# Gated cross-attention block: the prologue's loads, splits and turns in another order

### Which function is being tuned?

```python
def attention(q, k, v, Wq, Wk, Wv, Wd):          # q = layernorm(x), k = v = ctx
    queries = rope((q @ Wq.T).reshape(B, Sq, 32, 128).transpose(0, 2, 1, 3))
    keys    = rope((k @ Wk.T).reshape(B, Skv, 8, 128).transpose(0, 2, 1, 3))
    values  =      (v @ Wv.T).reshape(B, Skv, 8, 128).transpose(0, 2, 1, 3)
    keys, values = repeat(keys, 4, axis=1), repeat(values, 4, axis=1)
    scores = einsum("bhqd,bhkd->bhqk", queries, keys) * 128 ** -0.5
    attn = softmax(where(causal, scores, lowest))
    return einsum("bhqk,bhkd->bhqd", attn, values).reshape(B, Sq, 4096) @ Wd.T

x = x + tanh(g_xattn) * attention(layernorm(x), ctx, ctx, Wq, Wk, Wv, Wd)
x = x + tanh(g_ffn) * quantised_gated_ffn(layernorm(x))
```

### Which lines change?

The key weights of a block are asked for ahead of the store of an earlier block, token tiles 4 to 7 and most of the tables go to the end of the queue, and the constants come in parts with semaphores of their own: the identity, the keys' part of the rotary table, the rest. On TensorE the fourth tile is turned before the last key block in place of after it. ScalarE, GpSimd and VectorE get their prologue lists in an order to match; all four late tiles are normalised ahead of the first unit, and in that unit the first rotary product stands ahead of the low parts of the last two tiles.

```diff
@@ SyncE
             load_kv(1, whole, kv_in[1])
+            load_kv(2, whole, kv_in[2])
+            load_kv(3, whole, kv_in[3])
+            store_kv(0)
             load_x(0)
-            load_kv(2, whole, kv_in[2])
             load_x(1)
-            store_kv(0)
-            load_kv(3, whole, kv_in[3])
+            load_kv(4, whole, kv_in[4])
+            store_kv(1)
             load_x(2)
-            store_kv(1)
             load_x(3)
-            load_kv(4, whole, kv_in[4])
-            sp.dma_start(cst[:, :], consts).then_inc(cst_in, 16)
+            rope, rope_in = (v[:, C_ROPE:C_MASK].rearrange("p (a n) -> p a n", a=3) for v in (cst, consts))
+            sp.dma_start(cst[:, C_ID:C_ID + P], consts[:, C_ID:C_ID + P]).then_inc(id_in, 16)
+            sp.dma_start(rope[:, :, 0:KEYS], rope_in[:, :, 0:KEYS]).then_inc(kc_in, 16)
+            load_kv(5, whole, kv_in[5])
+            store_kv(2)
+            load_kv(6, whole, kv_in[6])
+            store_kv(3)
+            load_wq(0)
+            load_kv(7, whole, kv_in[7])
+            store_kv(4)
+            load_x(4)
+            load_x(5)
             sp.dma_start(gates[:, 0:1], g_att.partition_broadcast(P)).then_inc(gate_in, 16)
             sp.dma_start(gates[:, 1:2], g_ffn.partition_broadcast(P)).then_inc(gate_in, 16)
-            store_kv(2)
-            load_kv(5, whole, kv_in[5])
-            load_wq(0)
-            store_kv(3)
-            load_kv(6, whole, kv_in[6])
-            load_x(4)
-            load_x(5)
-            store_kv(4)
-            load_kv(7, whole, kv_in[7])
+            store_kv(5)
             load_x(6)
             load_x(7)
+            sp.dma_start(rope[:, :, KEYS:SEQ], rope_in[:, :, KEYS:SEQ]).then_inc(cst_in, 16)
+            sp.dma_start(cst[:, C_MASK:C_ALL], consts[:, C_MASK:C_ALL]).then_inc(cst_in, 16)
             for v in range(WDS):
                 load_wd(v)
-            store_kv(5)
             store_kv(6)
             store_kv(7)
@@ TensorE
             for b in range(KVB):
                 keys_values(b)
-                if b >= VB:
+                if b >= VB and b < KVB - 1:
                     turn_rows(0, b - VB)
+                if b == KVB - 2:
+                    turn_rows(0, BT - 1)
@@ VectorE, first unit
-                        for t in range(BT, HTILES):
-                            if half == 0 and t + 1 < HTILES:
-                                normalise(t + 1)
+                        for t in range(BT, BT + 2):
                             lower_rows(half, t)
                     turn_first(unit)
+                    if not filled:
+                        for t in range(BT + 2, HTILES):
+                            lower_rows(half, t)
@@ VectorE, prologue (from block 5 on)
+            lower_kv(5, 0, kv_lo_a)
+            value_low(3)
             normalise(1)
-            lower_kv(5, 0, kv_lo_a)
+            lower_kv(6, 0, kv_lo_a)
             key_rows(4)
             lower_rows(0, 0)
             normalise(2)
-            row_statistics(4)
-            lower_kv(6, 0, kv_lo_a)
-            row_statistics(5)
             key_rows(5)
+            lower_kv(7, 0, kv_lo_a)
             lower_rows(0, 1)
             normalise(3)
-            lower_kv(7, 0, kv_lo_a)
+            row_statistics(4)
+            row_statistics(5)
+            key_rows(6)
+            lower_rows(0, 2)
+            lower_rows(0, 3)
             row_statistics(6)
-            key_rows(6)
             row_statistics(7)
-            lower_rows(0, 2)
             aggregate(slice(BT, HTILES), HTILES)
+            reciprocal_root(2, slice(BT, HTILES), rstd1)
+            for t in range(BT, HTILES):
+                normalise(t)
             key_rows(7)
-            reciprocal_root(2, slice(BT, HTILES), rstd1)
-            normalise(4)
-            lower_rows(0, 3)
+            dve.wait_ge(cst_in, 32)
             dve.wait_ge(gate_done, 1)
@@ GpSimd
             for b in range(1, VB + 2):
                 lower_kv(b)
+            lower_kv(6)
+            add_keys(4)
             split_wq(0, 0)
             split_wq(0, 1)
-            add_keys(4)
-            lower_kv(6)
+            add_keys(5)
+            lower_kv(7)
             split_wq(0, 2)
             split_wq(0, 3)
-            add_keys(5)
-            lower_kv(7)
             add_keys(6)
```

More of the change, by code:

```diff
@@ L193, in gated_block @@
             res_far = sb(s, "res_far", [2, DIM], F32)
-        cst_in, gate_in = sem("cst_in"), sem("gate_in")
+        id_in, kc_in, cst_in, gate_in = sem("id_in"), sem("kc_in"), sem("cst_in"), sem("gate_in")
         ctx_in = [sem("ctx_in0"), sem("ctx_in1")]
@@ L505, in turn_rows @@
                 if half == 0 and t == 0:
-                    pe.wait_ge(cst_in, 16)
+                    pe.wait_ge(id_in, 16)
                 pe.wait_ge(xn_done, half * HTILES + t + 1)
@@ L971, in _ @@
             split_kv(1, 1)
-            value_out(0)
             split_kv(2, 0)
             split_kv(2, 1)
-            value_out(1)
+            value_out(0)
             split_kv(3, 0)
             split_kv(3, 1)
-            value_out(2)
+            value_out(1)
             act.wait_ge(eps_set, 1)
@@ L981, in _ @@
             split_kv(4, 1)
+            value_out(2)
             root(BT, slice(0, BT))
-            value_out(3)
             split_kv(5, 0)
             split_kv(5, 1)
+            value_out(3)
+            split_kv(6, 0)
+            split_kv(6, 1)
+            copy_rows(0, 0)
             split_wq(0, 0)
             split_wq(0, 1)
[L988 to L992, removed]
             copy_rows(0, 1)
@@ L995, in _ @@
             split_kv(7, 1)
+            split_wq(0, 2)
+            split_wq(0, 3)
             copy_rows(0, 2)
+            copy_rows(0, 3)
             root(HTILES, slice(BT, HTILES))
@@ L1001, in _ @@
                 split_wd(v)
-            copy_rows(0, 3)
             for half in range(HALVES):
@@ L1221, in key_rows @@
                 if b == VB:
-                    dve.wait_ge(cst_in, 16)
+                    dve.wait_ge(kc_in, 16)
                 dve.wait_ge(kv_ps, b + 1)
@@ L1481, in _ @@
             lower_kv(1, 0, kv_lo_a)
+            lower_kv(2, 0, kv_lo_a)
+            value_low(0)
+            lower_kv(3, 0, kv_lo_a)
             row_statistics(0)
-            value_low(0)
-            lower_kv(2, 0, kv_lo_a)
+            value_low(1)
             row_statistics(1)
-            value_low(1)
-            lower_kv(3, 0, kv_lo_a)
+            lower_kv(4, 0, kv_lo_a)
             row_statistics(2)
@@ L1490, in _ @@
             row_statistics(3)
-            lower_kv(4, 0, kv_lo_a)
             aggregate(slice(0, BT), BT)
-            value_low(3)
             reciprocal_root(1, slice(0, BT), rstd1)
             normalise(0)
+            lower_kv(5, 0, kv_lo_a)
+            value_low(3)
             normalise(1)
-            lower_kv(5, 0, kv_lo_a)
+            lower_kv(6, 0, kv_lo_a)
             key_rows(4)
```

### Where does the old version spend its time?

One profiled execution on the slowest core, in us unless ns is written; L12 is line 12 of the kernel. 1 busy time (PEld: TensorE's weight loads), 2 busy tenths in 40 slices (PEclk: granted clock), 3 DMA queues, 4 the chain that ended last, 5 costly groups with the idle time before them and its releaser, 6 DMA issues.

```text
span 1576.8 us, 19235 instructions
## 1 busy us (share of the span) xinstructions
PE 1488.0 (94%) x7488; PEld 1221.0 (77%) x7488; DVE 991.6 (63%) x1536; ACT 537.3 (34%) x829; POOL 624.8 (40%) x403
## 2 busy tenths in 40 slices
PE   6789999999999999998898999999999999966996
PEld 6678888888888888877777888888888888854553
DVE  4846565656565656565565656565656565668995
ACT  4314141414132313144232313231313232317884
POOL 2525343333333333330434333333333334114996
PEclk9889999999999999999999999999999999998999
DMA  9524222222222222227142212122222221192553
GB/s 307 183 60 97 55 74 56 74 56 74 56 74 56 69 60 64 66 62 240 28 164 58 74 42 74 42 69 48 62 52 59 54 57 38 43 277 87 194 180 141
DMA packets 192842, 142.92 MB, mean 91 GB/s; under 512 B 147184, under 2 KB 161520, under 8 KB 192368
## 3 DMA queue, kind: packets, MB, share of 16 engines
q1 hardware_dynamic: 192320, 138.54, 30.8%
q0 software_dynamic: 432, 3.15, 1.0%
HBM read 124.88 MB, written 19.92 MB: 92 GB/s over the span
## 4 chain that ended last, share of the span: by engine, by line
PE 81%; DVE 7%; ACT 3%; POOL 3%; DMA 2%; SPq 2%; issue 1%; POOLq 0%; ACTq 0%; DVEq 0%
PE psum L498 17%; PE psum L500 16%; PE psum L499 16%; PE psum L552 7%; PE psum L587 7%; PE psum L589 7%; PE psum L588 7%; POOL go L1165 2%; PE psum L561 2%; SPq L321 1%; DVE stat L1237 1%; DVE sc L1531 1%; ACT xg L1035 1%; DMA wv_raw<-in_wv_t 1%; ACT xu L1036 1%
## 5 line engine op out<-in xcount | busy, mean ns | idle before, releaser
L498 PE MATMUL psum<-xt_hi,wq_hi 128*128 128x512 f32 x1024 | 407.9, 398 | 17.4 <-DVE rot L1289 9.7
L500 PE MATMUL psum<-xt_hi,wq_lo 128*128 128x512 f32 x1024 | 401.7, 392 | 0.0
L499 PE MATMUL psum<-xt_lo,wq_hi 128*128 128x512 f32 x1024 | 401.5, 392 | 0.0
L1097 POOL TENSOR_TENSOR rot<-rot 128x1024 f32<-128x1024 f32 x64 | 153.6, 2400 | 464.4 <-DVE rot L1297 462.5
L1345 DVE TENSOR_TENSOR acc<-psum,acc 128x512 f32<-128x512 f32 x256 | 176.0, 689 | 164.3 <-PE psum L589 162.2
L1069 POOL TENSOR_TENSOR wd_lo<-wd_raw,wd_hi 128x512 fp32r<-128x512 f32 x128 | 164.4, 1291 | 230.7 <-ACT wd_hi L842 230.7
L498 PEld LDWEIGHTS psum<-xt_hi,wq_hi 128*128 128x128 f32 x1024 | 194.1, 190 | 57.4 <-DVE xt_lo L1193 7.9
L1193 DVE TENSOR_TENSOR vw_lo<-psum,vw_hi 64x512 fp32r<-64x512 f32 x256 | 176.2, 689 | 82.3 <-ACT vw_hi L878 76.4
L500 PEld LDWEIGHTS psum<-xt_hi,wq_lo 128*128 128x128 f32 x1024 | 194.0, 189 | 41.5
L499 PEld LDWEIGHTS psum<-xt_lo,wq_hi 128*128 128x128 f32 x1024 | 194.4, 190 | 38.7
L878 ACT ACTIVATE vw_hi<-psum 64x512 fp32r<-64x512 f32 x256 | 151.6, 592 | 211.6 <-PE psum L500 208.4
(11 more groups left out here) (128 smaller groups left out, 1965.6 us busy)
## 6 DMA issues: line engine op xcount, KB each, us to landing
wq_raw<-in_wq_t SPq DMA_DIRECT2D x128, 256.0 KB, 4.5
wd_raw<-in_wd_t SPq DMA_DIRECT2D x128, 256.0 KB, 3.0
acc<-in_x SPq DMA_DIRECT2D x16, 512.0 KB, 9.5
x_scratch<-acc SPq DMA_DIRECT2D x16, 512.0 KB, 6.9
xa<-x_scratch SPq DMA_DIRECT2D x16, 512.0 KB, 3.3
xb<-x_scratch SPq DMA_DIRECT2D x16, 512.0 KB, 4.3
xn<-in_x SPq DMA_DIRECT2D x10, 512.0 KB, 4.7
wk_raw<-in_wk_t SPq DMA_DIRECT2D x4, 1024.0 KB, 9.1
```

The source lines that it names most:

```text
L498: pe.matmul(dst, a_hi, b_hi, start=start, stop=False)
L499: pe.matmul(dst, a_hi, b_lo, start=False, stop=False)
L500: return pe.matmul(dst, a_lo, b_hi, start=False, stop=stop)
L1097: pool.tensor_tensor(rot[:, 0, :, :], rot[:, 0, :, :], rot[:, 1, :, :], ALU.add).then_inc(rope_done, 1)
```

### How fast was the old version?

| | before |
|---|---|
| time, median of 3 runs | 1579.97 us (1577.19 to 1580.86) |
| the profiled execution's own time | 1578.66 us |
| its span | 1576.8 us |
| TensorE busy | 1488.0 us (94%) |
| VectorE busy | 991.6 us (63%) |
| ScalarE busy | 537.3 us (34%) |
| GpSimd busy | 624.8 us (40%) |
| chain that ended last | TensorE 81%, VectorE 7%, ScalarE 3%, GpSimd 3%, DMA 2%, SyncE's queue 2% |

### What was expected?

TensorE was taken to set the end, so the queries' start (81.48 us before) counts: at most 20 us to win, 4 off for remaining waits, 2 added for clock, net 18 us, giving 1562 us, range 1554 to 1571.

### Faster or slower?

New time over old: 0.9953, so close to no change.

| | before | changed |
|---|---|---|
| time, median of 5 runs | 1579.97 us (1577.19 to 1580.93) | 1571.40 us (1571.32 to 1574.94) |
| ratio, 95% interval | | 0.9953 (0.9938 to 0.9967) |
| the profiled execution: own time, span | 1578.66, 1576.8 us | 1571.81, 1570.0 us |
| first query matmul | 81.48 us | 67.70 us |
| first query matmul of the second unit | 101.33 us | 97.93 us |

The account below looks back on a forecast made before the run.

Parts of the forecast that it names:

- at most 20 us from a prologue without gaps: Before the queries, TensorE undisturbed would end at about 61 us where queries began at 81.48: at most 20 us to win.
- 4 us off for waits that remain: Taken off the gain for late tiles, the root, and VectorE slowed beside GpSimd: 4 us.
- 2 us back for queries that start at full clock, The clock term: Queries start without the granted clock of 0.62 of 80 to 90 us: 2 us added to the gain.
- The step that failed: TensorE sets the end and is nearly always busy from the first query; only the queries' start, 81.48 us before, counts.
- The waits for late tiles: Waits for late token tiles, one of three items in the 4 us taken off; no size of their own.
- The question whether the loads keep up: About 14 MB up to the first query weights takes 45 us at 315 GB/s: just in time.
- The first query at about 61 us: Eight blocks from 9.68 us, four turns of 0.87 us and 2.2 us of half clock end at about 61 us.
- The last key weights were forecast to land near 50 us: Loads at 315 GB/s bring the last key weights near 50 us, just in time for a block due at 54.
- 2.2 us for half clock at the start: TensorE's half clock at the start of the prologue, 2.2 us within the sum that ends at about 61 us.
- "The root": One of the remaining waits in the 4 us taken off; no size of its own.
- The strongest way to slower: Last key load waits for its ring slot, holding late tiles and tables; half clock returns, near 1588 us; slower 0.04.

### Why the forecast of 1562 us missed

The forecast was a gain of 18 us: at most 20 us from a prologue without gaps, 4 us off for waits that remain, 2 us back for queries that start at full clock. Measured were 8.6 us.

- **Main cause.** The gaps in the prologue shrank as forecast in kind, and the first query matmul came 13.8 us earlier (81.48 to 67.70 us). But the first unit of queries then ran into a load that the change had hardly moved: the second query weights were issued at 83.64 us (85.14 before), behind the last key store in the one DMA queue. ScalarE waited 16.75 us for them, with the copies of turned tiles behind that wait in its list, and TensorE idled 11.94 us before the turn of tile 7. The first unit took 30.23 us in place of 19.85. With this load alone issued early, ahead of the last key store, the changed kernel took 1559.63 us, 11.8 us less, and its first unit 21.15 us; the same edit in the kernel before gained 1.6 us (1577.55). Between those two kernels the change is worth 17.9 us.
- **The step that failed** is the first: "From the first query matmul on it is nearly always busy, and the change leaves that part as it is; so what counts is when the queries begin". The change moved the queries, but not the load that their first unit needs, and 10.4 of the 13.8 us were lost there. The only term of the sum with room for this was "I take 4 us off for waits that remain (late tiles, the root, VectorE slowed beside GpSimd)", and its list left that load out. The waits for late tiles that it names did stay small: with the early load TensorE waited 0.70, 2.71 and 0.98 us for them. The question whether the loads keep up was asked for the prologue's loads only, not for the first load behind them.
- **Why the load hardly moved.** It stands behind the last key store, and that store waited for VectorE, which rotates the last keys only from 74.37 us, 6.7 us after their matmuls ended: the change had put the normalising of the four late tiles ahead of it. With the rotation first, GpSimd's list would still have held the keys' last sum until 75.60 us, only 0.9 us earlier than it came.
- **Moving the wait off ScalarE alone gave little.** With the copies ahead of the split and the load left late, the kernel took 1568.68 us: GpSimd's list had the same weights ahead of the first rotary sum, and the first scores waited 5.41 us.
- **The first query at about 61 us** was too early by 6.7 us. The last key weights were forecast to land near 50 us; their DMA was issued at 45.18 and took 8.20 us, to 53.38. And tile 3, whose turn now stands ahead of the last key block, was normalised only after VectorE had waited for those weights; its turn waited 3.76 us and the block began at 60.16 us where 54 was forecast. With the early load and tile 3 normalised first, the first query came at 62.60 us; the time, 1558.94 us, does not show that clear of noise. A smaller slip went the other way: the sum has 2.2 us for half clock at the start, while in the kernel before 12 matmuls from 9.68 to 12.46 us lost about 1.3 us against the 0.12 us spacing of full clock.
- **"The root"**, the reciprocal root for the late tiles and one of the waits that were to remain, cost nothing ahead of the first query. Before, its five steps on VectorE stood on the chain to the first query and took 4.3 us (75.06 to 79.31), with GpSimd at work; in the changed kernel they took 1.0 us (68.44 to 69.48), with GpSimd idle and the queries already running.
- **The strongest way to slower** was told as the last key load holding the late tiles and tables behind it, so that the first unit's turns stall and the half clock returns. Turns and clock did just that, but behind another entry of the same queue, the last key store, and it took back part of the gain, not all.
- **The clock term** held at the start: from 70 to 80 us the queries ran at a granted clock of 1.00, where the kernel before had 0.62 in its first stretch of queries (80 to 90 us). It was lost again: after the idle of 11.94 us the clock was 0.59 from 90 to 100 us. The Trainium skill, page "TensorE: Matmul & The Clock Gate", Part 1: The HAM clock gate, puts it as "the default state is throttled, and activity releases the throttle"; the trace agrees, with these numbers.
- **That 17.9 us lie beside the 18 forecast is in part luck.** In the profiled executions of the two kernels with the early load the queries began 16.9 us earlier (83.08 to 66.16), near the 16 that the sum has after its 4 us off; but the first unit was 2.5 us longer (18.60 to 21.15), which the sum does not have, and the two spans differ by 15.0 us.

That ScalarE let tile 5, turned by about 75 us, lie until 91.21 us shows a list that is worked off in order; with the copies put ahead of the split it was copied at 75.10 us. The Trainium skill, page "TensorE: Matmul & The Clock Gate", in its opening table of specifications, gives ScalarE, VectorE and GpSimd strict first-in first-out queues; the trace agrees for ScalarE, with that 16.75 us wait.

### What carries over to other kernels?

When a stage is pulled forward, ask for the first load behind it too: look up when it is issued, what stands ahead of it in its queue, and which engine's list has its consumer ahead of work that TensorE needs. A wait of 1.61 us in the old profile became one of 16.75 us when its consumer moved and it did not. The Trainium skill, page "DMA: Bandwidth & Descriptors", Rules for kernel authors, advises to issue a DMA early and to wait on its semaphore late; here the early issue gave 11.8 us in the changed kernel, and placing the waiting instruction later on one engine gave 2.7 us.

### What was unexpected of the hardware?

In the changed kernel's last key block the first matmuls start 0.21 us apart, after TensorE had idled 3.76 us; in the kernel with the load of the second query weights issued early it had idled 3.27 us there and they start 0.12 us apart, the spacing of full clock. The granted clock was 0.50 from 58 to 64 us in the one and 1.00 in the other. The same block took 7.5 us (60.16 to 67.70) in the one and 5.9 us (60.25 to 66.16) in the other, so a half microsecond less of idle went with 1.6 us less for the same matmuls. In the kernel with ScalarE's copies ahead of the split TensorE had idled 3.69 us there; the granted clock was 0.50 from 60 to 62 us, and the block took 6.8 us (60.87 to 67.64). These are single executions.

The last three of VectorE's five steps on 128 x 4 values, the root for the late tiles, took 1.18 to 1.19 us each in the kernel before, while GpSimd worked (74.36 to 79.30 us), and 0.16 to 0.22 us in the changed kernel, while GpSimd was idle (64.22 to 70.53 us). Two of them, before and changed:

```profile
75.68 1.19 DVE L1255 SCALAR_TENSOR_TENSOR newton<-mv,eps,newton 128x4 f32<-128x4 f32 x1
76.90 1.19 DVE L1258 TENSOR_SCALAR newton<-newton 128x4 f32<-128x4 f32 x1
```

```profile
68.86 0.22 DVE L1261 SCALAR_TENSOR_TENSOR newton<-mv,eps,newton 128x4 f32<-128x4 f32 x1
69.11 0.17 DVE L1264 TENSOR_SCALAR newton<-newton 128x4 f32<-128x4 f32 x1
```

The first two steps took 0.18 and 0.37 us before, beside the same work of GpSimd, and no run changed that work alone; so that GpSimd is the cause is not shown.
